# Twelve throwaway products in place of five in the second attention of a graph network

### Which function is being tuned?

```python
xh = (x @ W).reshape(N, H, D)
a_src = jnp.einsum('nhd,hd->nh', xh, att_src)
a_dst = jnp.einsum('nhd,hd->nh', xh, att_dst)
e = jax.nn.leaky_relu(a_src[src] + a_dst[dst], NEG_SLOPE)
m = jax.ops.segment_max(e, dst, num_segments=N)
e = jnp.exp(e - m[dst])
denom = jax.ops.segment_sum(e, dst, num_segments=N)
alpha = e / denom[dst]
out = jax.ops.segment_sum(xh[src] * alpha[:, :, None], dst, num_segments=N)
```

### What does the change do?

At the end of each group of the second attention twelve products are issued instead of five. Nothing else is changed; the values that the kernel returns do not depend on them.

```diff
@@ sum_on_tensor
                 sums_of(pe, j, h, range(6, 8))
                 if later:
                     turn_hot(pe, *later)
-                keep_warm(psum[:, 3, :], 5)
+                keep_warm(psum[:, 3, :], 12)
```

### Where does the old version spend its time?

How to read it: one execution, slowest core, us unless ns; L and a number is a source line. 1 busy time by engine, 2 the same in 40 slices (tenths; PEclk the granted TensorE clock), 3 DMA queues, 4 the chain that set the end, 5 groups by cost and what they waited for, 6 DMA issues and landing times. The chain is left out here.

```text
span 8191.5 us, 86985 instructions
## 1 busy us (share of the span) xinstructions
PE 6277.1 (77%) x23527; PEld 3491.2 (43%) x23527; DVE 5511.5 (67%) x13043; ACT 1651.6 (20%) x5142; POOL 4521.7 (55%) x4616
## 2 busy tenths in 40 slices
PE   1377777777737787778888889988878868888884
PEld 1135555555524333334444444433333344444442
DVE  8788998899885666654444444444444378888887
ACT  0022222222220000000000035510000044444441
POOL 1004455455537777777777721157777726666660
PEclk9998888888866556679888989975565589999997
DMA  0255555555553333344444454433333444444443
GB/s 7 64 207 154 153 157 157 156 154 156 154 155 100 98 98 96 98 108 133 130 129 132 132 138 164 164 123 102 101 103 100 96 146 113 113 114 114 115 109 100
DMA packets 446200, 1011.98 MB, mean 124 GB/s; under 512 B 98365, under 2 KB 213609, under 8 KB 439076
## 3 DMA queue, kind: packets, MB, share of 16 engines
q0 software_dynamic: 240960, 702.53, 32.1%
q1 hardware_dynamic: 204772, 303.99, 11.2%
HBM read 845.67 MB, written 160.28 MB: 123 GB/s over the span
## 5 line engine op out<-in xcount | busy, mean ns | idle before, releaser
L736 PE MATMUL psum<-rows,oh 128*128 128x257 f32 (+2 forms) x8800 | 3490.5, 513 | 816.8 <-DMA rows<-h_tab,src_i 195.1
L736 PEld LDWEIGHTS psum<-rows,oh 128*128 128x128 f32 x8800 | 1770.0, 235 | 2349.2 <-issue 673.8
L743 DVE TENSOR_TENSOR acc<-acc,psum 128x264 f32 (+2 forms) x3520 | 1479.6, 420 | 1163.2 <-PE psum L736 1085.7
L701 POOL DMA_INDIRECT rows<-qv_tab,src_i x880 | 851.4, 968 | 1395.3 <-PE psum L736 668.4
L701 POOL DMA_INDIRECT rows<-xh_tab,src_i x880 | 834.9, 949 | 613.8 <-PE psum L736 315.0
L701 POOL DMA_INDIRECT rows<-h_tab,src_i x880 | 914.0, 1039 | 290.9 <-issue 250.1
L701 POOL DMA_INDIRECT rows<-hw_tab,rel_i x880 | 878.5, 998 | 283.7 <-issue 241.6
L701 POOL DMA_INDIRECT rows<-h_tab,wts x880 | 879.5, 999 | 268.1 <-issue 241.9
L743 DVE TENSOR_TENSOR kh<-kh,psum 128x257 f32 x880 | 371.2, 422 | 639.5 <-PE psum L736 623.1
L891 PE MATMUL psum<-kh,oht 128*128 x1760 | 628.0, 492 | 1.2 <-ACT oht L1004 1.2
L1182 DVE TENSOR_TENSOR rows<-rows 128x512 f32<-128x512 f32 x880 | 575.7, 685 | 8.7
(11 more groups left out here) (341 smaller groups left out, 7237.4 us busy)
## 6 DMA issues: line engine op xcount, KB each, us to landing
wts<-hots SPq DMA_DIRECT2D x220, 256.0 KB, 3.8
hw_tab<-acc SPq DMA_DIRECT2D x50, 1024.0 KB, 4.1
part_tab<-rows SPq DMA_DIRECT2D x50, 512.0 KB, 3.8
rows<-part_tab SPq DMA_DIRECT2D x50, 512.0 KB, 5.5
hots<-oh SPq DMA_DIRECT2D x74, 256.0 KB, 2.7
rows<-qv_tab,src_i POOLq DMA_INDIRECT x880, 3.8
rows<-h_tab,src_i POOLq DMA_INDIRECT x880, 2.8
rows<-h_tab,wts POOLq DMA_INDIRECT x880, 2.8
```

The costliest lines, as they stand in the source:

```text
L701: nc.gpsimd.indirect_dma_start(rows[:, b, 0:width], None, table, bass.IndirectOffsetOnAxis(index, 0)).then_inc(ring[b], 16)
L736: nc.tensor.matmul(psum[:, banks[b % len(banks)], 0:width], oh[:, b // GROUP, b % GROUP], rows[:, b, at:at + width], start=True, stop=True ...
L743: nc.vector.tensor_tensor(to, to, psum[:, banks[b % len(banks)], 0:width], ALU.add).then_inc(acc_done, 1)
```

### What were the times without the change?

| | before |
|---|---|
| median of 3 runs | 8181.86 us (8176.61 to 8197.22) |
| profiled execution, time | 8193.67 us |
| profiled execution, span | 8191.5 us |
| mean granted TensorE clock of the span | 0.812 |
| TensorE busy (matmul) | 6277.1 us, 77% |
| VectorE busy | 5511.5 us, 67% |
| throwaway products in the whole kernel (L832) | 1979 in the trace, 553.3 us busy |

### What was expected?

VectorE, busy 170 of 200 us, and L921 in its chain were taken to set the group's period. From 8182 us, 82 us for later L921 less 6 us given back, 76 us net, made 8258 us, range 8238 to 8279.

### Did it help?

New time over old: 1.0072, so slower.

| | before | after |
|---|---|---|
| median of 8 runs each | 8184.54 us (8176.61 to 8197.22) | 8243.63 us (8237.96 to 8251.41) |
| ratio | | 1.0072, 95% interval 1.0061 to 1.0083 |
| profiled execution, time | 8193.67 us | 8258.46 us |
| profiled execution, span | 8191.5 us | 8256.2 us |
| mean granted TensorE clock | 0.812 | 0.813 |

The account below looks back on a forecast made before the run.

Parts of the forecast that it names:

- Main cause: Second attention, end of a group: L921, which VectorE waits for, stands behind the throwaway products and starts 0.75 us later.
- More products can give no clock back: Second attention: TensorE already has its full clock, 1.00, so more throwaway products only fill idle time or push work.
- The first term: VectorE's gap before L1166 grows by 0.75 us in each of 109 groups with a successor, 82 us in all.
- The second: Waits before the scan L1114, 11.6 us in 92 groups, may vanish in part: say 6 us come back.
- The rival that VectorE would fill its gap with other work and absorb all: VectorE's gap before L1166: other work absorbs the 0.75 us, time stays at 8182 us; within 0.3%, chance 0.06.

### Why was the prediction right, and which terms were off?

The forecast was 8258 us with a range of 8238 to 8279, and slower with a chance of 0.92. Measured were 8243.63 us, slower by 59 us.

- Main cause, as forecast: `maxima_of`, eight matmuls (L921) that VectorE waits for, stands right behind the throwaway products in TensorE's order. In the group read, five products left 0.78 us of room: 0.61 us of idle time of TensorE and 0.17 us by which back-to-back matmuls overlap. Seven more take 1.51 us, and the eight matmuls started 0.74 us later. VectorE's gap before its next step grew from 0.72 to 1.38 us. With eight products at the end the kernel took 8188.88 us against 8187.24, no difference. With twelve at the end and three in place of ten ahead of the sums, so no product more than before, it took 8290.29 us, slower still. VectorE's gap was then 1.45 us a group, near the 1.41 of the changed kernel, and the rest came from a lower clock, 0.90 against 1.00 in the stretch from 7100 to 7300 us. So the place of the products decides, not their number.
- "More products can give no clock back": right. In the stretch from 6771 to 7771 us the granted clock is 1.00 before and after.
- The first term that was mis-sized is the price of the late matmuls. The forecast took 0.75 us for each group, 82 us in all. In the group that it was read from these matmuls did start 0.74 us later, but that group had less room than the mean one: TensorE's idle time ahead of them was 0.61 us there and 0.67 us as a mean of 91 groups, a figure that the prediction names and doesn't use in its sum. As a mean they started 0.70 us later, and over the 110 groups VectorE's gaps grew by 75.3 us (155.3 - 80.0). So the term was about 7 us too large.
- The second is what comes back. It was put at 6 us, on the ground of 11.6 us of waits before VectorE's scan of the scores. It was 14.2 us (75.3 - 61.1, the growth of the stage from the first group to the last). The scan needs the marks, small copies of ScalarE that tell it where a target's edges begin. In the kernel before they ended last in three of four groups, behind source rows that had just landed. Of the 15.5 us by which the scan's delays shrank, about half lay in waits that the table of idle time didn't show, and the forecast had nothing for them. VectorE's instructions overlap by about 0.1 us at their ends, so such a wait shows as no gap between two of them, only as a missing overlap: in the group read 0.45 us from start to start, where 0.34 is possible. The long, visible waits of the scan fell from 13.9 to 7.2 us over the stage, which is the part forecast.
- Shown by the runs: with ScalarE's marks written ahead of its long copy, the kernel with five products took 8170.94 us, 16 us less than before, and the one with twelve 8246.66 us, no less than the changed kernel. Between these two the seven products cost 75.7 us, and in the traces nothing comes back. So the 59 us are the price of the late maxima less what the kernel before had been losing to ScalarE's late marks. That these belong to a second, nearly equally long loop through the gathers is argued from the trace and not shown.
- The rival that VectorE would fill its gap with other work and absorb all did not come about: nothing stands in VectorE's program between the maxima and the step that needs the eight matmuls except one addition, which was there already.

### What carries over to other kernels?

Throwaway products are free only up to the room ahead of the next matmul that somebody waits for. Read that room as the gap before it plus the overlap of back-to-back matmuls, divide by the spacing of the products (here 0.78 us by 0.216, three more). Take the room as a mean over many groups, not from one. Put such products where TensorE's idle time costs it its clock, as 1.94 us ahead of the sums did in many groups here. When a loop gets longer by some amount, look for waits on other engines that it held as well: they come back and take their part off the price. Such waits can be hidden as missing overlaps, so compare the start-to-start distance of two neighbours in both traces, not only the idle column.

### What did the runs show of the hardware that wasn't expected?

With three throwaway products in place of ten ahead of the sums, TensorE was idle there for 1.94 us in each group. In the group read a clock of 0.50 over the whole of the stretch 7101 to 7103 us followed, in the middle of a loop whose mean clock had been 1.00. In other groups the same idle time passed with the clock at 1.00. With ten products and 0.43 us of idle time at the same place the clock held. In the stretch 7100 to 7300 the mean fell to 0.90.

VectorE's second scan (L1151; L1154 where the marks come first) takes 0.31 us or 0.37 us, by when GpSimd's gather L701 begins. In the kernel before, and then in the kernel after:

```profile
7112.46 0.95 POOL L701 DMA_INDIRECT rows<-xh_tab,src_i  x1 [0.30 <-issue]
7112.57 0.31 DVE L1151 TENSOR_TENSOR_SCAN wts<-wts 128x72 f32<-128x72 f32 x1
```

```profile
7108.18 0.37 DVE L1151 TENSOR_TENSOR_SCAN wts<-wts 128x72 f32<-128x72 f32 x1
7108.21 0.95 POOL L701 DMA_INDIRECT rows<-xh_tab,src_i  x1 [0.30 <-issue]
```

If the gather starts 0.1 us ahead of the scan, the scan takes 0.31 us; if it starts 0.03 us into it, 0.37 us. In all 660 groups of the six traces the scan takes 0.34 us or more only where a gather starts within 0.05 us behind the scan's start; from 0.05 us before it or earlier, and from 0.05 us behind it on, it takes 0.31 us. Where TensorE ends last, as in the kernel after, this costs nothing. The 0.06 us that the marks-first kernel with five products missed is the same size, and there the scan is the slow one in 88 of 110 groups, against 25 in the kernel before. That the two engines meet at a shared resource is argued from these times, not shown. The Trainium skill, "SBUF — State Buffer", section "🔬 SBUF: two separate sides", says that among the engines only the port pair shared by VectorE and GpSimd causes contention; no run here tells whether it is that port.
